# Four graph layers on one core: the columns of C turned with a hand-over for each of their two copies

## What was changed

`turn_c` no longer calls `turn_sources` but holds the loop over the ten blocks itself. It waits for ScalarE's copy of tile j - 1 ahead of block 0, and for VectorE's copy ahead of block 4 (`BANK // P` is 4), and it counts `cs_ps` up at block 3 and at block 9. ScalarE's copy of tile j waits for the odd count, VectorE's for the even one. The blocks, banks and copies are those of before.

```diff
             def turn_c(j):
                 for q in c_quarters(j):
                     pe.wait_ge(sem("c_back%d" % q), 32 if q == 0 else 16)
-                if j > 0:
-                    pe.wait_ge(sem("cs_ev"), j)
-                    pe.wait_ge(sem("cs_ev_dve"), j)
-                turn_sources(j, 3, "cs_ps")
+                m = rows(j)
+                for t in range(T):
+                    n = rows(t)
+                    if j > 0 and t == 0:
+                        pe.wait_ge(sem("cs_ev"), j)
+                    if j > 0 and t == BANK // P:
+                        pe.wait_ge(sem("cs_ev_dve"), j)
+                    i = nc.tensor.transpose(PS[0:m, 3 * BANK + t * P:3 * BANK + t * P + n], cd[0:n, t, j * P:j * P + m],
+                                            ident[0:n, 0:n])
+                    if t in (BANK // P - 1, T - 1):
+                        i.then_inc(sem("cs_ps"), 1)
...
             def c_out_by_dve(j):
                 n = rows(j)
-                dve.wait_ge(sem("cs_ps"), j + 1)
+                dve.wait_ge(sem("cs_ps"), 2 * j + 2)
                 ve.tensor_copy(cs[0:n, j, BANK:N], PS[0:n, 4 * BANK:3 * BANK + N]).then_inc(sem("cs_ev_dve"), 1)
...
             def c_out_of_psum(j):
                 n = rows(j)
-                act.wait_ge(sem("cs_ps"), j + 1)
+                act.wait_ge(sem("cs_ps"), 2 * j + 1)
                 sc.copy(cs[0:n, j, 0:BANK], bank(3)[0:n]).then_inc(sem("cs_ev"), 1)
```

## The computation

```python
    # L2, its end: h = message_feats @ W1 + b1, then
    h = jax.nn.relu(_layernorm(h, gamma, beta))
    h = jax.nn.relu(h @ W2 + b2)
    valid = (row_sum > 0)[:, None]
    return jnp.where(valid, h, jnp.float32(0.0))
...
    h = jnp.maximum(_layernorm(x, axis=-1), 0.0)
    # L3
    summed = jax.ops.segment_sum(x[src], dst, num_segments=n)
    deg = jax.ops.segment_sum(jnp.ones_like(src, dtype=x.dtype), dst, num_segments=n)
    agg = summed / jnp.maximum(deg, 1.0)[:, None]
    out = agg @ W_l.T + b_l + x @ W_r.T
    out = jax.nn.relu(out)
...
    x = x + _L3_gnn_ref(...)
```

## The kernel as it stood

| | before |
|---|---|
| median of three executions | 1165.61 us |
| lowest, highest | 1161.20, 1166.24 us |
| the profiled execution's own time | 1164.15 us |
| its span in the profile | 1162.2 us |
| its mean granted TensorE clock | 0.973 |
| TensorE busy | 1066.3 us, 92% |
| VectorE busy | 598.7 us, 52% |
| ScalarE busy | 446.0 us, 38% |
| GpSimd busy | 157.7 us, 14% |

### One profiled run, no edit

The page is one execution under the profiler, slowest core; times in us unless marked ns, Lnnn a source line. Parts: engine busy times, 40 slices in busy tenths (PEclk is TensorE's granted clock), DMA queues, the critical chain, the costliest instruction groups (busy, mean ns, idle before and its releaser), DMA issues.

```text
span 1162.2 us, 16827 instructions
## 1 busy us (share of the span) xinstructions
PE 1066.3 (92%) x5904; PEld 693.0 (60%) x5904; DVE 598.7 (52%) x1743; ACT 446.0 (38%) x762; POOL 157.7 (14%) x182
## 2 busy tenths in 40 slices
PE   6988877789998999899999999999989997999998
PEld 3455555545544455577777777775546896555443
DVE  6889998820386101465665665664447335400132
ACT  5601454420345300555655655652336414500000
POOL 0000000000024100233333100004637012000000
PEclk9999988889999999899999999999999998999999
DMA  5003699990010010454544200017001050100011
GB/s 165 1 0 89 172 249 245 239 262 17 0 62 0 1 37 1 157 145 139 148 139 142 93 1 2 1 40 279 1 0 46 1 195 28 37 1 1 9 40 40
DMA packets 73041, 93.63 MB, mean 81 GB/s; under 512 B 7113, under 2 KB 63120, under 8 KB 72966
## 3 DMA queue, kind: packets, MB, share of 16 engines
q1 hardware_dynamic: 72966, 92.62, 27.2%
HBM read 58.00 MB, written 34.60 MB: 80 GB/s over the span
## 4 chain that ended last, share of the span: by engine, by line
PE 76%; DVE 7%; issue 5%; DMA 5%; ACT 4%; SPq 2%; DVEq 0%; ACTq 0%
PE PS L787 8%; PE PS L589 8%; PE PS L770 7%; PE PS L928 7%; PE PS L742 7%; PE PS L963 6%; PE PS L556 6%; PE PS L713 5%; PE PS L612 5%; DMA edge_parts<-X 5%; PE PS L528 2%; DVE R L1233 2%; PE PS L699 2%; PE PS L890 2%; PE PS L910 2%
## 5 line engine op out<-in xcount | busy, mean ns | idle before, releaser
L556 PE MATMUL PS<-HT,R 125*128 125x313 bf16 x636 | 139.5, 358 | 35.2 <-ACT X L1437 15.9
L1222 DVE CUSTOM_DVE_ANT_0 HT<-PS,CD 128x1250 f32<-128x1250 f32 (+1 forms) x80 | 116.3, 1454 | 68.9 <-issue 68.9
L556 PEld LDWEIGHTS PS<-HT,R 125*128 x636 | 98.3, 172 | 76.5 <-issue 56.1
L770 PE MATMUL PS<-K,HT 128*128 128x128 f32 (+2 forms) x800 | 112.4, 280 | 15.1 <-DVE R L1233 14.4
L1527 ACT COPY R<-PS 128x512 f32<-128x512 f32 (+1 forms) x120 | 64.8, 574 | 122.7 <-PE PS L770 120.7
L1547 ACT ACTIVATE HT<-HT,soft 128x1250 f32<-128x1250 f32 (+1 forms) x80 | 107.1, 1338 | 10.2 <-DVE soft L1225 3.1
L770 PEld LDWEIGHTS PS<-K,HT 128*128 128x128 f32 (+2 forms) x800 | 84.0, 140 | 43.2 <-DVE R L1233 23.6
L1116 DVE TENSOR_SCALAR HT<-BC,HT 125x314 bf16<-125x314 f16 x316 | 91.8, 361 | 19.5 <-PE PS L556 17.6
L742 PE MATMUL PS<-R 64*128 64x512 f32 (+3 forms) x480 | 97.0, 536 | 3.1 <-DVE soft L1222 3.1
L787 PE MATMUL PS<-R 128*64 128x128 f32 (+2 forms) x1600 | 94.2, 273 | 0.0
L1437 ACT COPY X<-PS 128x626 f32<-128x626 f32 x80 | 52.5, 687 | 108.8 <-PE PS L556 75.9
(11 more groups left out here) (220 smaller groups left out, 1389.2 us busy)
## 6 DMA issues: line engine op xcount, KB each, us to landing
edge_parts<-X SPq DMA_DIRECT2D x160, 156.5 KB, 4.9
R<-edge_parts SPq DMA_DIRECT2D x60, 156.5 KB, 2.4
CD<-edge_sums SPq DMA_DIRECT2D x1, 6250.0 KB, 20.9
CD<-edge_parts SPq DMA_DIRECT2D x10, 469.5 KB, 4.7
BC<-edge_parts SPq DMA_DIRECT2D x30, 156.5 KB, 2.4
CD<-edge_parts SPq DMA_DIRECT2D x3, 1565.0 KB, 11.0
edge_sums<-R SPq DMA_DIRECT2D x20, 156.5 KB, 2.9
R<-edge_parts SPq DMA_DIRECT2D x18, 155.5 KB, 2.4
```

Of the source, the lines that this page charges most:

```text
L556: return mm(bank(b0 + h, QUART), stat, hot, start=first, stop=True, skip_group_check=True)
L770: m = nc.tensor.transpose(PS[0:rows(j), o:o + n], Pb[u % 2][a][0:n, j * P:j * P + rows(j)], ident[0:n, 0:n])
L1222: ve.tensor_tensor_reduce(Pb[s][a][0:n], PS[0:n, a * N:(a + 1) * N], cd[0:n, t, :], 1.0, -3e38, ALU.add, ALU.max, soft[0:n, s, a:a + 1]).t ...
```

## Expected

Neither engine is full: the loop of turn, copy, turn bounds tiles 1 to 3, and VectorE, nearly full after the gain, the next stage. 2.3 us plus 1.5 us make 3.8 us of 1165.6: 1161.8 us, between 1157.5 and 1165.5.

## On the chip

The edit hardly moved the run time (-0.42%).

| | before | after |
|---|---|---|
| median of 20 executions each | 1166.13 us | 1161.39 us |
| lowest, highest | 1160.96, 1169.48 us | 1158.38, 1164.98 us |
| ratio of the times, 95% interval | | 0.9958, 0.9945 to 0.9972 |
| the profiled execution's own time | 1164.15 us | 1158.38 us |
| its span | 1162.2 us | 1156.4 us |

The kernel became 4.7 us faster, 0.42%; by the interval, 3.3 to 6.4 us. The medians before the prediction were of three executions, these are of twenty. In the kernel after, L904 is the line of `turn_c`'s transposes, L1313 VectorE's copy and L1605 ScalarE's.

The account below looks back on a forecast made before the run.

Parts of the forecast that it names:

- The sum of 3.8 us: Whole predicted gain of 1165.6 us: 2.3 us at tiles 1 to 3 and 1.5 us among the next stage's products.
- The loop of turn, copy, turn is the path for tiles 1 to 3: Tiles 1 to 3 are turned with little beside them, so the loop bounds; four tenths of a turn are hidden.
- The term of 2.3 us for tiles 1 to 3: Hidden four tenths of each turn: 0.5 us for tile 1, 0.87 and 0.93 us for tiles 2 and 3.
- The clock as a possible extra of up to 2 us: At tiles 2 and 3, granted clock 0.76: shorter idle times may delay or avoid the fall, up to 2 us more.
- Every second tile gains 0.5 us among the products of the next stage, 1.5 us in all: Third layer's last stage: three long waits of about 1.2 us hide 0.5 us each; short ones of 0.28 us nothing.
- 6.6 us of waits as the ceiling: TensorE's eight waits for VectorE's copies, 6.6 us in all, as the most that the new order can hide.
- Half of the hidden time might be lost to ScalarE's order of work: Counter-effect where the change acts: half of the hidden time may be lost again to ScalarE's order of work.
- The way to a slower time, a fall to half clock in the sums behind: Short turns' rhythm moves a half-clock fall into the following sums, adding some 5 us after the gain: 1167 us.

## Looking back

### Why the prediction came out nearly right

The prediction was 1161.8 us, 3.8 us less than before. Measured were 1161.39 us, 4.7 us less. The main cause is that the first four of ten blocks of a turned tile of C now run on TensorE while VectorE still copies the tile before out of the other two PSUM banks. With TensorE's granted clock at 1.00 in both, the part of the kernel from the first turned block to the fourth layer's sums takes 34.60 us in the old order and 31.61 us in the new one: 3.0 us. The rest of the 4.7 us fits a second effect, a fall of TensorE's clock that cost 2.7 us in some executions of the old order and was seen in none of the new. How much of the median it carries, the runs don't settle: the interval of the gain, 3.3 to 6.4 us, begins just above the 3.0 us of order and holds the 5.7 us of order and a full fall.

That the time came so near is in part luck. The sum of 3.8 us holds 3.0 us of order and 0.8 us of clock that it took for order, and twenty executions of the kernel before have a median 0.5 us above that of the three from which the 3.8 us were taken off (1166.13 against 1165.61 us).

**The loop of turn, copy, turn is the path for tiles 1 to 3: right.** VectorE's copy of 0.93 us stayed on the chain of waits. What stands behind it went from ten blocks (1.26 us at full clock) to six (0.85 us), and TensorE started 0.04 instead of 0.14 us after the copy. That is 0.5 us a tile, and the change for tiles 0 to 3 alone gained 1.49 us there.

**The term of 2.3 us for tiles 1 to 3: the step that was mis-sized.** It took four tenths of each turn as the profile before had it, 2.18 and 2.32 us for tiles 2 and 3, as if those turns would stay at half clock with four blocks hidden. With the new order they ran at full clock, and the order gave 1.49 us where 2.3 stood. The two profiles differ in that stage by 3.43 us. The other 1.94 us are the clock: 11.09 us at a granted clock of 0.76, 9.15 us at 1.00, in the same order of work.

**The clock as a possible extra of up to 2 us: right.** The whole fall cost 2.7 us, as the first products of the following stage also ran at half clock before, which adds 0.8 us to those 1.94. Of this, 0.8 us stood already in the term of 2.3 us; the 1.9 us left are the extra between the two profiles. What the prediction did not have is that the fall is no fixed cost of the old order: the same order ran once at half clock and once without any fall. That idle time of TensorE brings it is what two kernels bear out in which VectorE's copies of tiles 0 to 3 were done twice: with TensorE idle in the waits of 1.8 to 2.0 us the clock fell to half (40.49 us), with unneeded transposes in them it stayed at 1.00 (37.75 us). That is one trace of each. The Trainium skill, page "TensorE: Matmul & The Clock Gate", section "What's actually happening", says that TensorE's clock is granted by how busy it has been of late, and that the same kernel can meet the lower clock for a differing number of matmuls from run to run. The traces here agree with the first by that pair of kernels, and with the second by 0.76 in one execution and 1.00 in another for the same order.

**Every second tile gains 0.5 us among the products of the next stage, 1.5 us in all: the sum right, one reason not.** Changing tiles 0 to 3 alone left that stretch at 25.46 us, the whole change brought it to 23.95 us, so tiles 4 to 9 are worth 1.51 us. At full clock in both orders, the steps from one node tile's first product to the next became 0.23, 0.27, 0.02, 0.48, 0.01 and 0.49 us shorter for tiles 4 to 9: three times 0.5 us, the first split over two tiles. VectorE's waits for the relu behind the products fell as foreseen, from 3.5 us in four waits (2.7 us at full clock) to 0.9 us in one. But it is not so that nothing can be hidden where the wait is short. In the kernel after, four blocks of tile 6 run from 978.67 to 979.27 us under VectorE's copy that starts at 978.54 us, and still TensorE then waits 0.25 us. They gain nothing because that turn is not on the path: in this stage the chain of waits of both profiles passes through the turns of tiles 5, 7 and 9 alone, and over the others through VectorE's own work.

**6.6 us of waits as the ceiling: true of the hiding only.** At full clock the waits fell from 6.4 to 3.2 us, and 3.0 us of that became time. A clock that stands was outside of this ceiling, and the profiles differ by 5.7 us.

**Half of the hidden time might be lost to ScalarE's order of work: it was not.** All 1.5 us arrived in the stage where ScalarE has much other work (busy for 17.3 of 23.95 us after the change). With TensorE's waits split but both copies released after the tenth block, the part from the first turned block to the sums took 32.26 us, a gain of 2.34 of the 2.99 us. ScalarE's earlier start adds the rest, 0.3 to 0.65 us, and only in tiles 1 to 3.

**The way to a slower time, a fall to half clock in the sums behind: it did not come.** From the first sum to the end both profiles take 160.1 us, at a granted clock of 1.00.

### What to carry to other kernels

Where one buffer passes between a producer and two consumers that read different banks of it, wait for each consumer only ahead of the blocks that overwrite its bank: what can be hidden is the producer's first part. It counts only where the producer's work lies on the path: ahead of tiles 5, 7 and 9 it did, and at tiles 6 and 8, where the blocks were hidden as well, it gave 0.02 us or less. Before pricing a piece by its duration in the profile, look at the granted clock of that stretch: a piece at half clock can shrink by itself when the idle time ahead of it goes, as two turns here went from 2.2 and 2.3 us to full clock. A gain of 0.3% is lost in the times of a few executions, but a stretch between two instructions that both kernels have can give it to the hundredth of a microsecond: 31.61 us in two kernels with the new order. Two jumps have to be taken off first, here 0.31 us of a slow VectorE operation and 2.7 us of the clock.

### What the runs showed of the hardware

- In one stage the same instructions in the same order met half clock in one execution and not in another, with 2.73 us between them. TensorE had been idle for 0.85 to 1.03 us ahead of each of three turns in a row in both. With 1.8 to 2.0 us of idle time there the clock fell (one trace), with 0.3 to 0.7 us it did not (six traces). Idle times of 0.9 to 1.3 us ahead of every second turn of the next stage, with products between them, brought no fall in any of the six traces that have them.
- In the kernels of the experiments the program is the same up to the first turned block, but that block starts between 964.59 and 980.33 us, between 964.59 and 973.45 us in those of one chip. These early stages hide a gain of 3 us in single executions.
- TensorE started six blocks 0.04 us after VectorE's copy, and ten blocks 0.14 us after it.
- Where a product of two tensors on VectorE (98 x 128 elements) and a sum of two tensors on GpSimd (128 x 128) start within 0.01 us of each other, one of the two was slow in every trace: VectorE's took 0.29 us and GpSimd's 0.60 us in seven traces, 0.60 and 0.45 us in three. The second case moved the turns behind it by 0.31 us.
